# Banded attention and feed-forward on one core: the values' projection moved ahead of the second transpose of a pass, and its copy into the same pass

**Profile.** One profiled execution on the slowest core, in us unless ns is written; L12 is line 12 of the kernel. 1 busy time (PEld: TensorE's weight loads), 2 busy tenths in 40 slices (PEclk: granted clock), 3 DMA queues, 4 the chain that ended last, 5 costly groups with the idle time before them and its releaser, 6 DMA issues. The chain is left out here.

```text
span 959.3 us, 23220 instructions
## 1 busy us (share of the span) xinstructions
PE 923.4 (96%) x8023; PEld 808.9 (84%) x8023; DVE 765.4 (80%) x2873; ACT 586.1 (61%) x1836; POOL 411.0 (43%) x782
## 2 busy tenths in 40 slices
PE   4899999999999999999999999999999998999997
PEld 3478898989898989898888989898988886888896
DVE  4856878787878787878879787878787887888876
ACT  3246667675756666757676666666675776544543
POOL 3513444443535354444353534444444444335433
PEclk9999999999999999999999999999999999999999
DMA  9100000000000000000000000000000030000101
GB/s 324 47 1 4 5 1 2 1 2 2 2 1 2 2 2 1 2 2 2 2 2 1 1 2 2 2 2 2 2 2 1 2 100 1 23 24 30 38 23 45
DMA packets 12812, 17.02 MB, mean 18 GB/s; under 512 B 588, under 2 KB 11493, under 8 KB 12696
## 3 DMA queue, kind: packets, MB, share of 16 engines
q1 hardware_dynamic: 11992, 13.35, 4.1%
q10 hardware_dynamic: 704, 2.17, 0.6%
HBM read 11.22 MB, written 4.19 MB: 16 GB/s over the span
## 5 line engine op out<-in xcount | busy, mean ns | idle before, releaser
L1339 POOL TENSOR_SCALAR s<-s,neg_em,inv 128x256 f32<-128x256 f32 x512 | 277.9, 556 | 0.1
L926 ACT ACTIVATE s<-s,neg_m 128x256 f32<-128x256 f32 x512 | 254.4, 501 | 0.0
L1121 DVE CUSTOM_DVE_ANT_0 s<-ps_st,masks 128x256 f32<-128x256 f32 x512 | 186.2, 420 | 0.6 <-issue 0.6
L1336 POOL TENSOR_TENSOR r<-em,inv 128x12 f32<-128x12 f32 x128 | 27.1, 212 | 355.9 <-DVE inv L1153 355.9
L663 PE MATMUL ps_st<-ident,s 128*128 128x128 f32 x1024 | 134.8, 275 | 3.9 <-DVE m L1121 2.6
L924 ACT ACTIVATE em<-neg_m 128x4 f32<-128x4 f32 x128 | 26.6, 208 | 175.6 <-DVE neg_m L1126 175.6
L699 PE MATMUL ps_row<-pt,v 128*64 128x128 f32 (+1 forms) x1536 | 125.3, 312 | 0.7 <-DVE ot_lo L1139 0.7
L663 PEld LDWEIGHTS ps_st<-ident,s 128*128 128x128 f32 x1024 | 113.0, 141 | 14.0 <-issue 7.7
L1133 DVE COPY pt<-ps_st 128x512 f32<-128x512 f32 x128 | 87.5, 684 | 36.8 <-PE ps_st L663 34.9
L699 PEld LDWEIGHTS ps_row<-pt,v 128*64 128x64 f32 x1536 | 91.5, 137 | 27.7 <-issue 1.0
L926 ACT ACTIVATION_READ_ACCUMULATOR s<-s,neg_m 128x1 f32 x512 | 98.5, 192 | 0.0
(11 more groups left out here) (258 smaller groups left out, 2364.2 us busy)
## 6 DMA issues: line engine op xcount, KB each, us to landing
x_res<-in_x SPq DMA_DIRECT2D x8, 512.0 KB, 10.3
out<-f_y SPq DMA_DIRECT2D x14, 256.0 KB, 2.1
raw_k<-in_wk ACTq DMA_DIRECT2D x1, 1024.0 KB, 9.0
raw_v<-in_wv SPq DMA_DIRECT2D x1, 1024.0 KB, 10.3
raw_q<-in_wq ACTq DMA_DIRECT2D x1, 1024.0 KB, 11.9
raw_o<-in_wo SPq DMA_DIRECT2D x1, 1024.0 KB, 10.4
f_int_gate<-in_w_gate SPq DMA_DIRECT2D x1, 768.0 KB, 4.6
f_int_up<-in_w_up SPq DMA_DIRECT2D x1, 768.0 KB, 7.8
```

Source lines behind the costliest of these rows:

```text
L926: last = nc.scalar.activation(s[:, slot, u, :], s[:, slot, u, :], ACT.Exp, bias=neg_m[:, slot, u:u + 1], accum_out=total[:, slot, u:u + 1])
L1121: nc.vector.tensor_tensor_reduce(out=s[:, slot, u, :], in0=ps_st[k % 2][h][:, tile * WIN:(tile + 1) * WIN], in1=masks[:, at:at + WIN], sca ...
L1339: last = nc.gpsimd.tensor_scalar(s[:, slot, u, :], s[:, slot, u, :], neg_em[:, slot, u:u + 1], inv[:, slot, u:u + 1], ALU.add, ALU.mult)
```

**Old kernel.**

| what | value |
|---|---|
| median of 3 runs (lowest to highest) | 959.34 us (957.86 to 961.06) |
| the profiled execution's own time | 961.05 us |
| its span in the profile | 959.3 us |
| PE busy | 923.4 us, 96% |
| DVE busy | 765.4 us, 80% |
| ACT busy | 586.1 us, 61% |
| granted clock of TensorE, mean | 0.994 |
| transposes A start, passes j = 3, 0, 1, 2 of one chunk's round | 502.06, 511.97, 521.94, 532.29 us |
| projection V start, scores' start, in the pass at 502.06 us | 506.91, 508.47 us |

**Computes.**

```python
def attn(x, Wq, bq, Wk, bk, Wv, bv, Wo, bo):        # x: (2, 2048, 256), 16 heads of 64
    Q, K, V = (x @ Wq + bq), (x @ Wk + bk), (x @ Wv + bv)   # each split into heads
    scores = einsum('bhid,bhjd->bhij', Q, K)
    columns = where(band, scores, 0.0)              # band: |i - j| <= 64; zeros stay in the softmax
    return (softmax(columns) @ V) @ Wo + bo         # heads merged before Wo
x = x + layernorm(attn(layernorm(x)))
x = x + layernorm(down(silu(gate(h)) * up(h)))      # h = layernorm(x); 768 hidden, int weights / 127
```

**Patch.** PE's order in a pass becomes transposes A, projection A, projection V, transposes B, projection B. `projection_order()` follows it, so the banks alternate in the order A, V, B: now A waits for the copy of the values of the pass before, V for B of the pass before, and B for A of the same pass. DVE copies the values of pass m near the end of pass m, ahead of the low part of projection B, and no longer between the first copies of pass m + 1.

```diff
 def projection_order():
     for m in range(MACROS):
         if m + 1 < MACROS:
-            order += [("qk", 2 * m + 2), ("qk", 2 * m + 3)]
+            order.append(("qk", 2 * m + 2))
         if value_piece(m):
             order.append(("v",) + value_piece(m))
+        if m + 1 < MACROS:
+            order.append(("qk", 2 * m + 3))
     return order
...
 # TensorE, macro(m_)
                     project_qk(2 * m_ + 2)
                 if m_ == 0:
                     transpose_x(1, 0)
+                if value_piece(m_):
+                    project_v(*value_piece(m_))
                 if m_ in (1, 2):
                     turn_sums(m_ - 1)
                 if in_range(behind):
...
                 if j == 3 and c + 2 < CHUNKS:
                     transpose_x(c + 2, 0)
-                if value_piece(m_):
-                    project_v(*value_piece(m_))
...
 # VectorE, macro(m_)
                 if in_range(behind):
                     second_weights_out(2 * behind)
-                if in_range(masked_now) and value_piece(masked_now):
-                    values_out(*value_piece(masked_now))
                 if in_range(out):
                     output_lo(out)
...
                     x_lo(c + 1, 1)
+                if value_piece(m_):
+                    values_out(*value_piece(m_))
                 if j == 2 and c >= 1:
                     rt_low(c - 1, ps_misc)
...
 # VectorE, behind the passes
             second_weights_out(older_a)
-            values_out(*value_piece(MACROS - 2))
             second_weights_out(older_b)
```

**Forecast.** PE, busy 96% of the span, was taken as the bound; a net +0.2 to 0.5 us a chunk over 14 or 15 chunks gave 3 to 7 us more. Forecast 963 us, 8 in 10 between 953 and 970, slower 0.53.

**After the run.**

| kernel | median of 3 (lowest to highest) | profiled execution, its span |
|---|---|---|
| before | 959.34 us (957.86 to 961.06) | 961.05 us, 959.3 us |
| after | 973.89 us (970.50 to 974.18) | 970.50 us, 968.7 us |

The account below looks back on a forecast made before the run.

Parts of the forecast that it names:

- That PE bounds the kernel and that only PE's waits count: Whole kernel: PE is busy 96% of the span, so the change can only win or lose what PE waits.
- The sum: Per chunk, pass j = 1: -0.4, +0.3, +0.2 to 0.4, +0.1 to 0.2; +0.2 to 0.5 us, 3 to 7 us over 14 or 15.
- Pass j = 3 as one that hides the delay: Pass j = 3: the long output projection there hides the delay; no size given.
- the transposes of x reach ScalarE 0.3 us later: Pass j = 1: the transposes of x reach ACT about 0.3 us later, behind the later projection B.
- The copy's delay as one of pass j = 1 alone: The 0.6 us copy, ahead of B's low part in pass j = 0, delays masks; priced only for pass j = 1.
- The masks 0.4 to 0.6 us later: B's low part and all masks after it come later by this; transposes A in j = 1 wait 0.2 to 0.4 us.
- A gain of 0.4 us a round: Pass j = 1: projection B no longer waits for the copy of the values; 0.4 us a chunk, about 6 us in all.
- 0.3 us back for its new wait for the low part of A: Pass j = 1: projection B would start at 526.7 but needs A's low part, ending at 527.02; 0.3 us lost.
- its other terms: Pass j = 1, besides masks: -0.4 us for the copy wait, +0.3 for B, +0.1 to 0.2 for the slipped A.

**Why the prediction was wrong in size though right in direction.**

The main cause: in the new order PE ends projection B, and the transposes of x behind it, 1.38 us later in its pass. ScalarE's high parts and VectorE's low part of B follow, the masks of the next scores stand behind that low part in VectorE's program, and transposes A, the first work of PE's next pass, wait for those masks. The copy of the values, now ahead of the same low part, adds to that delay. PE's waits for masks grew from 2.6 to 14.4 us, and transposes A start 0.22, 0.50 and 0.18 us later behind the products ahead of them in passes j = 0, 1 and 2 of a round (medians). With the masks of the first pair put ahead of that low part, and all else as in the changed kernel, the time fell from 973.89 us (1.0144 times the kernel before) to 961.59 us (1.0029 times), and a round of four passes from 46.67 to 45.99 us, where the kernel before has 45.98. The same edit made the kernel before 11.3 us slower, so it is no general gain. The 3.5 us that the changed kernel with this edit still takes over the one before lie outside these rounds.

Point by point:

- **That PE bounds the kernel and that only PE's waits count: right.** Its busy time went from 923.4 to 920.9 us while the time rose by 14.5 us.
- **The sum: 0.2 to 0.5 us a round, all of it in pass j = 1, 3 to 7 us over 14 or 15 rounds. This is the step that failed.** For pass j = 1 itself it came out: that pass went from 10.23 to 10.56 us, 0.33 us a round. But passes j = 0 and j = 2 stood in the sum with nothing, and they lose 0.20 and 0.18 us a round, 5.3 us in 14 rounds; the last seven passes lose 1.9 us more, one of them taking 11.65 us instead of 10.33.
- **Pass j = 3 as one that hides the delay: right for the delay that enters it, wrong for the one made in it.** Its own length is unchanged (15.83 and 15.81 us). But in it B's low part is 1.38 us later and the first mask 0.94 us, and the transposes of pass j = 0 wait: 10.17 us instead of 9.97. The prediction had the transposes of x reach ScalarE 0.3 us later. That is what pass j = 0 shows (0.28 us), where ScalarE is busy with exponentials; in j = 3 it sits idle and the whole 1.38 us come through. With the copy cut to 64 columns in the changed kernel, or moved up in its pass, pass j = 0 kept its 10.15 and 10.16 us, so here it is PE's order and not the copy. With the first pair's masks put ahead of B's low part the 0.22 us ahead of its transposes A are gone.
- **The copy's delay as one of pass j = 1 alone: too narrow.** It reaches j = 2 too. That pass takes 10.13 us in the changed kernel, 10.12 us with the copy alone moved, and 9.92 us with the copy moved up in its pass.
- **The masks 0.4 to 0.6 us later, so that transposes A wait 0.2 to 0.4 us in pass j = 1: right in kind, somewhat small.** The masks are 0.54 us later in that round, the recorded wait is 0.41 us, and the median loss there is 0.50 us.
- **A gain of 0.4 us a round, because projection B no longer waits for the copy of the values, and 0.3 us back for its new wait for the low part of A:** taken together fair, though the gain alone is worth nothing. With the copy cut to 64 of 512 columns in the kernel before, the wait for it went away and the kernel took 958.41 us beside 958.19 us: projection V, next in line, needs the low part of A, which ended at 527.02, and V started at 527.07. The prediction had both numbers and charged the late low part to the new order, which leaves 0.1 us of gain. In the changed kernel the inside of pass j = 1 is 0.18 us shorter (8.16 and 8.34 us), with B's wait shown as 3.3 us over 10 times, one of them 1.2 us. Where the masks no longer hold transposes A, that gain is gone: with the first pair's masks put ahead of B's low part, B waits 0.52 us, and the inside of the pass takes 8.49 us.
- **The two halves as causes.** PE's order costs 8.5 us by itself (966.93 and 958.41 us, both with the short copy), the copy's new place 5.5 us by itself (963.70 us, PE's order unchanged). The two add up to 14.0 of the 14.5 us, and both delay the masks: PE waits for these, or, through the exponentials behind them, for the low part of A. The prediction had both, but gave the copy 0.6 us of delay and the later transposes of x 0.3 us, and PE's order turned out the dearer half.

So the direction and pass j = 1 were reasoned, and rightly; that the total for j = 1 fits as well as it does is in part luck, as its mask term was too small and its other terms a little too dear.

The Trainium skill, Perfetto Trace Analysis, section Optimization Strategies, says to optimize the engines that block the critical path when the matmul engine idles for them. The trace agrees and adds a condition: VectorE was 80% busy and then 79%, and what mattered was not its load but the order of two pieces of its work, the masks and one low part.

What stays open: 3.3 us of the 14.5 aren't in the attention passes of the two profiled executions (11.2 us). The profiled one after was the fastest of its three (970.50 us), the profiled one before the slowest (961.05 us). The slowest run after, 974.18 us, had the same mean granted TensorE clock as the fastest, 0.998, so the clock doesn't explain those 3.7 us; there is no trace of it.

**What to carry to other kernels.**

When a wait on the bounding engine is to be removed, look at what the next instructions behind it wait for and when that arrives: in this kernel a low part that ended 0.05 us ahead of V made the removal of a wait of 0.4 us worth nothing by itself. Price a delay in every pass that it passes through, and not only in the one that it was found in: here two passes left at nothing lost as much as the one that was priced. When a piece of work is moved later on one engine, follow it through every engine that handles its result to what stands behind it in their programs, pass by pass; unrelated work in program order, here the masks behind B's low part, is delayed with the dependent one. A place for a copy is good where its engine waits anyway, not where the copy's data happens to be ready.

**What the runs showed of the hardware that was not expected.**

A VectorE operation of four elements a partition, the negated maximum, takes 0.17 us, but in pass j = 1 it is recorded with 0.93 us before the change and 0.57 us after. It ends in each case when GpSimd's addition of the residual does. Timelines of the kernel before, GpSimd and VectorE:

```profile
521.40 1.28 POOL L1350 TENSOR_TENSOR x_res<-x_res,y 128x512 f32<-128x512 f32 x1
```

```profile
521.77 0.93 DVE L1126 TENSOR_SCALAR neg_m<-m 128x4 f32<-128x4 f32 x1
```

and of the kernel after:

```profile
525.87 1.28 POOL L1351 TENSOR_TENSOR x_res<-x_res,y 128x512 f32<-128x512 f32 x1
```

```profile
526.60 0.57 DVE L1128 TENSOR_SCALAR neg_m<-m 128x4 f32<-128x4 f32 x1
```

The ends are 522.68 and 522.70, then 527.15 and 527.17; with the masks first in the changed kernel they are 525.65 and 525.67, and with the masks first in the kernel before 527.69 and 527.72, where the small operation is recorded with 1.62 us. ScalarE's exponentials wait for this small result, and the low part of A comes behind them, so the addition is a gate of pass j = 1, the longest of the short ones in both kernels. With the masks first in the kernel before it also held the low part of B, and that pass took 10.91 us and not 10.23. No run moved the addition, so what it costs isn't measured. The Trainium skill, SBUF — State Buffer, section SBUF: two separate sides, describes a port pair that VectorE and GpSimd share as "an **exclusive lock**, not a bandwidth split". By that page a VectorE operation in a 2-port mode, or one with two inputs in SBUF beside a GpSimd operation that reads SBUF, can't run with one of GpSimd: the one that starts second waits until the first is done. The four pairs of ends, 0.02 or 0.03 us apart, agree with the blocking. Which mode the small operation runs in isn't in the trace, so it is not shown that this lock is the cause. In the last two pairs it is recorded as starting 0.04 and 0.32 us ahead of the addition, while the GpSimd operations before that still ran.
